# Feed-forward stage in one fused two-layer kernel: the output product and its copy placed between the second and third pair of gate products

## What was changed

The output product (`output`) and ScalarE's copy of it (`result`) are put elsewhere in a turn, and the banks are given out anew.

- TensorE: pairs 0 and 1 of the gate products, then the output product, then pairs 2 and 3. Before, all four pairs came first.
- The gate banks: pairs 0 and 1 and the output take banks 0 to 4 of the ring, which the turn before has used; pair 2 takes bank 5 and bank 0, pair 3 banks 1 and 2. The waits go with that: the output waits for the last hidden activation of the turn before (bank 4), the second products of pairs 2 and 3 and the first of pair 3 wait for SiLU and factor 0 and SiLU 1 of this turn, and the second hidden product's second block waits for the output's copy.
- ScalarE: the first upper part of the gate and the copy of the output come after factor 1, and no longer behind the last upper part.
- The output products of the last two sequences, after the last turn, keep the bank that they had.

```diff
-    z1_at = [ring[(2 * j) % RING] for j in range(NB)]
-    z2_at = [ring[(2 * j + 1) % RING] for j in range(NB)]
-    y_at = ring[8 % RING]
+    z1_at = [ring[i] for i in (0, 2, 5, 1)]
+    z2_at = [ring[i] for i in (1, 3, 0, 2)]
+    y_at, y_last = ring[4], ring[2]
...
         def batch(n):
...
             factor(s, 1)
+            gate_upper(s, 0)
+            if not (first or second):
+                result(s.back(2))
             silu(s, 2)
             factor(s, 2)
-            gate_upper(s, 0)
+            gate_upper(s, 1)
             silu(s, 3)
             factor(s, 3)
             serve(n, 1)
-            for j in range(1, NB):
-                gate_upper(s, j)
+            gate_upper(s, 2)
+            gate_upper(s, 3)
             if not last:
                 input_upper(s.back(-1))
-            if not (first or second):
-                result(s.back(2))
             serve(n, 2)
...
-        def gates(s):
-            pe.wait_ge(xh_ok, s.count(1, 1))
-            pe.wait_ge(xl_ok, s.count(1, 1))
-            for j in range(NB):
+        def gates(s, pair):
+            if pair == 0:
+                pe.wait_ge(xh_ok, s.count(1, 1))
+                pe.wait_ge(xl_ok, s.count(1, 1))
+            for j in (2 * pair, 2 * pair + 1):
                 if j == 0:
                     pe.wait_ge(e_ok, s.count(NB, NB))
-                    pe.wait_ge(a_ok, s.count(NB, NB))
-                elif j < NB - 1:
-                    pe.wait_ge(hh_ok, s.count(NB, 2 * j))
-                else:
-                    pe.wait_ge(a_ok, s.count(NB, NB + 1))
+                elif j == 1:
+                    pe.wait_ge(hh_ok, s.count(NB, 2))
+                elif j == 3:
+                    pe.wait_ge(b_ok, s.count(NB, NB + 1))
                 product(z1_at[j][:, :], [W1 + j], [x_h[:, :]], [x_l[:, :]], z1_mm)
                 if j < 2:
                     pe.wait_ge(hh_ok, s.count(NB, 2 * j + 1))
-                elif j < NB - 1:
-                    pe.wait_ge(b_ok, s.count(NB, 3))
                 else:
-                    pe.wait_ge(b_ok, s.count(NB, NB + 1))
+                    pe.wait_ge(a_ok, s.count(NB, NB + j - 1))
                 product(z2_at[j][:, :], [W2 + j], [x_h[:, :]], [x_l[:, :]], z2_mm)
...
         def batch(s, has_output=True, has_second=True):
-            gates(s)
+            gates(s, 0)
+            pe.wait_ge(hh_ok, s.count(NB, NB))
             if has_output:
-                pe.wait_ge(a_ok, s.count(NB, NB + 2))
                 output(s.back(2))
+            gates(s, 1)
             if has_second:
-                for o, (done, more) in enumerate(((b_ok, 2), (a_ok, 3), (b_ok, 3), (a_ok, 4))):
-                    pe.wait_ge(done, s.count(NB, NB + more))
+                for o, (done, count) in enumerate(((b_ok, s.count(NB, NB + 2)), (y_ok, s.count(1, 1)),
+                                                   (a_ok, s.count(NB, NB + 3)), (b_ok, s.count(NB, NB + 3)))):
+                    pe.wait_ge(done, count)
                     second(s.back(1), o)
             pe.wait_ge(a_ok, s.count(NB, 2 * NB))
+            first(s, 0)
             pe.wait_ge(b_ok, s.count(NB, 2 * NB))
-            first(s, 0)
-            pe.wait_ge(y_ok, s.count(1, 1))
             first(s, 1)
```

More of the change, by code:

```diff
@@ L920, in recur_and_second_layer, with y_bank @@
     ring = [banks[:, i, :] for i in (0, 1, 3, 2, 4, 5)]
-    z1_at = [ring[(2 * j) % RING] for j in range(NB)]
-    z2_at = [ring[(2 * j + 1) % RING] for j in range(NB)]
-    y_at = ring[8 % RING]
+    z1_at = [ring[i] for i in (0, 2, 5, 1)]
+    z2_at = [ring[i] for i in (1, 3, 0, 2)]
+    y_at, y_last = ring[4], ring[2]
+    def y_bank(q):
+        return y_last if q.turn is None and q.off >= SLOTS - 2 else y_at
     h2_at = [ring[(9 + o) % RING] for o in range(NB)]
@@ L1919, in result @@
             act.wait_ge(y_out, q.count(16, 16))
-            act.activation(y_t[:, :, :].rearrange("p t d -> p (t d)"), y_at[:, :], ACT.Copy).then_inc(y_ok, 1)
+            act.activation(y_t[:, :, :].rearrange("p t d -> p (t d)"), y_bank(q)[:, :], ACT.Copy).then_inc(y_ok, 1)
         def batch(n):
@@ L2298, in output @@
             pe.wait_ge(e_ok, q.count(NB, 3 * NB))
-            nc.tensor.matmul(y_at[:, :], c.one_rows[:, :], c.ob_rows[:, :, :].rearrange("p t d -> p (t d)"), start=True, stop=False)
+            y = y_bank(q)
+            nc.tensor.matmul(y[:, :], c.one_rows[:, :], c.ob_rows[:, :, :].rearrange("p t d -> p (t d)"), start=True, stop=False)
             for t in range(NT):
@@ L2302, in output @@
                 for k in range(NB):
-                    ins = nc.tensor.matmul(y_at[:, tokens], e_f[:, k, tokens], c.w3[:, k, :], start=False,
+                    ins = nc.tensor.matmul(y[:, tokens], e_f[:, k, tokens], c.w3[:, k, :], start=False,
                                            stop=t == NT - 1 and k == NB - 1)
@@ L2319, in lower_parts @@
                     if s.turn is None and s.off == 0:
-                        unread_products(h1_at[1], 4)
+                        unread_products(h1_at[3], 4)
                     pe.wait_ge(gl_ok, s.count(NB, k + 1))
```

## The computation

```python
xn = _layernorm(x, axis=-1)
x = x + _L0_attn_ref(xn, ...) + _L0_ffn_ref(xn, ...)      # first layer
...                                                       # then a second layer on the result

def _L0_ffn_ref(x, w1_w, w1_s, w2_w, w2_s, h1_w, h1_s, h2_w, h2_s, w3_w, w3_s):
    h = jax.nn.silu(_tlin(x, w1_w, w1_s)) * _tlin(x, w2_w, w2_s)      # 128 -> 512, twice: the gate products
    h = jax.nn.gelu(_tlin(h, h1_w, h1_s), approximate=False)          # 512 -> 512: first
    h = jax.nn.gelu(_tlin(h, h2_w, h2_s), approximate=False)          # 512 -> 512: second
    return _tlin(h, w3_w, w3_s)                                       # 512 -> 128: the output product
```

## Where the time went without the edit

| | |
|---|---|
| time, median of three runs | 816.92 us (811.57 to 817.61) |
| the profiled execution | 813.44 us, its span 811.7 us |
| TensorE matmul busy | 731.4 us (90%) |
| VectorE busy | 727.2 us (90%) |
| GpSimd busy | 644.1 us (79%) |
| ScalarE busy | 591.0 us (73%) |

### Its profile

How to read it: one execution, slowest core, us unless ns; L and a number is a source line. 1 busy time by engine, 2 the same in 40 slices (tenths; PEclk the granted TensorE clock), 3 DMA queues, 4 the chain that set the end, 5 groups by cost and what they waited for, 6 DMA issues and landing times.

```text
span 811.7 us, 13074 instructions
## 1 busy us (share of the span) xinstructions
PE 731.4 (90%) x3325; PEld 515.9 (64%) x3325; DVE 727.2 (90%) x2036; ACT 591.0 (73%) x1363; POOL 644.1 (79%) x640
## 2 busy tenths in 40 slices
PE   4979788699999999999999999986699999999998
PEld 2434344467787888778887788762356666666565
DVE  5979898899999999998998979996578888899887
ACT  7878776789778887887888788785565566666631
POOL 3767788697977897879888779766789778889873
PEclk9999999799999999999999999997999999999999
DMA  6678665600512416161151160510623202211001
GB/s 163 200 240 259 202 207 195 162 14 16 142 39 54 89 39 142 39 143 39 39 103 40 39 143 26 160 32 13 182 69 118 66 27 66 66 53 39 2 27 40
DMA packets 136073, 75.75 MB, mean 93 GB/s; under 512 B 74826, under 2 KB 118860, under 8 KB 136012
## 3 DMA queue, kind: packets, MB, share of 16 engines
q1 hardware_dynamic: 134956, 74.58, 32.9%
q10 hardware_dynamic: 1056, 0.52, 0.2%
HBM read 39.86 MB, written 33.55 MB: 90 GB/s over the span
## 4 chain that ended last, share of the span: by engine, by line
PE 61%; ACT 10%; POOL 4%; issue 3%; DVE 2%; POOLq 0%; DVEq 0%; ACTq 0%
PE f_ps L2266 15%; PE f_ps L2268 10%; PE f_ps L2402 7%; PE f_ps L2303 6%; PE f_ps L2403 6%; PE f_ps L2379 4%; PE f_ps L2273 4%; ACT L1896 2%; ACT f_a L1896 1%; PE r_rec L2431 1%; ACT f_hh L1911 1%; PE r_rec L2437 1%; ACT f_h L1910 1%; DVE l_qs L1321 1%; PE r_rec L2421 1%
## 5 line engine op out<-in xcount | busy, mean ns | idle before, releaser
L1646 POOL TENSOR_TENSOR l_kv<-l_qkv 128x1024 f32<-128x1024 f32 x64 | 124.9, 1956 | 21.6 <-PE f_ps L2403 19.6
L1247 DVE TENSOR_REDUCE r_rec<-r_pg 128x32 f32<-128x288 f32 x256 | 113.0, 441 | 0.6 <-ACT r_pg L1865 0.6
L1518 POOL TENSOR_TENSOR f_hl<-f_h,f_hh 128x512 fp32r<-128x512 f32 x64 | 82.1, 1311 | 33.1 <-ACT f_hh L1911 33.1
L1321 DVE TENSOR_TENSOR l_qs<-f_ps,l_qd 128x1024 f32<-128x1024 f32 x64 | 78.1, 1221 | 27.4 <-PE f_ps L2403 20.8
L1259 DVE TENSOR_REDUCE r_gain<-r_kw 128x64 f32<-128x256 f32 x256 | 102.3, 400 | 0.0
L2266 PE MATMUL f_ps<-f_hh,w_hi 128*128 128x512 f32 x256 | 101.2, 395 | 0.4 <-ACT f_b L1900 0.4
L2266 PE MATMUL f_ps<-f_gh,w_hi 128*128 128x512 f32 x256 | 100.0, 390 | 1.3 <-POOL f_gl L1518 1.2
L1526 POOL TENSOR_TENSOR f_g<-f_a,f_b 128x512 f32<-128x512 f32 x64 | 82.2, 1296 | 22.1 <-ACT f_b L1900 22.1
L1267 DVE SCALAR_TENSOR_TENSOR r_rec<-r_rec,lam,r_gain 128x64 f32<-128x64 f32 x256 | 70.1, 274 | 19.2 <-ACT r_w L1876 19.2
L1518 POOL TENSOR_TENSOR f_gl<-f_g,f_gh 128x512 fp32r<-128x512 f32 x64 | 82.2, 1297 | 4.8 <-ACT f_gh L1906 4.6
L1328 DVE TENSOR_REDUCE l_o_in<-l_qs 128x128 f32<-128x1024 f32 x64 | 77.2, 1211 | 0.6
(11 more groups left out here) (227 smaller groups left out, 2103.7 us busy)
## 6 DMA issues: line engine op xcount, KB each, us to landing
scratch_xnT<-p_xnT SPq DMA_DIRECT2D x16, 256.0 KB, 2.2
scratch_K<-p_kout SPq DMA_DIRECT2D x16, 256.0 KB, 2.4
scratch_fac<-p_fac SPq DMA_DIRECT2D x16, 256.0 KB, 2.0
scratch_R<-p_rr SPq DMA_DIRECT2D x16, 256.0 KB, 2.9
scratch_P<-p_pp SPq DMA_DIRECT2D x16, 256.0 KB, 2.3
first_x<-scratch_xnT SPq DMA_DIRECT2D x16, 256.0 KB, 3.5
first_xt<-in_L_attn_x_dram SPq DMA_DIRECT2D x16, 256.0 KB, 3.0
scratch_W<-r_w SPq DMA_DIRECT2D x16, 256.0 KB, 4.0
```

What stands on the lines that cost most here:

```text
L1247: dve.tensor_reduce(w_here(g, blk), pg[q][:, at, :, :, :].rearrange("p (v g) i k -> p v g i k", g=G)[:, :, g, :, :], AX.X, ALU.add).then_i ...
L1321: dve.tensor_tensor(qs[s % 2][:, :].rearrange("p (h v k) -> p h v k", h=H, k=DH), score_banks(s)[:, :, :].rearrange("p a (h v k) -> p (a h ...
L1518: pool.tensor_tensor(lower, full, upper.bitcast(F32), ALU.subtract).then_inc(done, 1)
L1646: pool.tensor_tensor(dst, k, v, ALU.mult).then_inc(kv_ok, 1)
```

## A guess before measuring

TensorE was taken to set the pace in the turns: 14 x 1.14 = 16 us saved, less about 0.5 us for the second turn and 2 us for saves and the second layer's start, net -13, from 816.9 to 804 us; 8 in 10 between 798 and 813.

## Measured

Run time went down by 2.6%.

The changed kernel takes 792.20 us, the median of four runs (791.82 to 794.45); the kernel before takes 814.75 us, now also the median of four (811.57 to 817.61). The ratio is 0.9738, with a 95% interval of 0.9714 to 0.9762: 22.5 us less, where 13 had been forecast.

A forecast was written before the change was run, and what follows sets the result against it.

The forecast's parts named there:

- what the output product covers: TensorE's turns: output product, about 3.5 us, before pairs 2 and 3 lets SiLU and factors finish, so neither pair should wait.
- the term of the sum: Feed-forward turns with an output: 0.79 us standing plus 0.35 us slower matmuls removed per turn, 14 x 1.14 = 16 us.
- what was taken off: Second turn, without output, loses about 0.5 us; saves waiting for VectorE and the second layer's start cost 2 us.
- The other side: ScalarE waits for GpSimd's gate, the copy comes late, second hidden product slips 1.5 us a turn: about 823 us; slower 0.05.
- The rival: Recurrence: ScalarE's new order makes saves sooner, so VectorE no longer waits for them and the time comes from there; no chance given.

## Review

### Why the mechanism was right and the gain was 22.5 us, not 13

**The cause.** The time came from TensorE's standing, once in each turn, for the bank that the turn's first SiLU reads. In the kernel before, TensorE waited 14.3 us for it in the 14 turns with an output product, in those turns of the changed kernel not at all, and the changed kernel with only that wait put back took 830.78 us where it takes 792.20 without. The turns of the two traces went from 23.54 us in the mean (function loads at 194.75 and 500.72 us, 13 turns apart) to 22.04 (195.57 and 482.10). From the first gate product to the last hidden activation the feed-forward took 370.2 us before (152.90 to 523.15) and 349.5 after (153.88 to 503.35), 20.8 less. The two profiled executions themselves are only 19.0 us apart (spans of 811.7 and 792.7 us), as the turns began 1.0 us later in the second and 0.8 us were lost behind them; the remaining 3.5 of the 22.5 us lie between these two executions and the medians, and no trace accounts for them.

**Right: what the output product covers.** It was forecast that the output product, about 3.5 us, would fill the time in which ScalarE changes its function and computes SiLU and factor 0 and 1, and that the copy would be done in time. In the trace after, the output runs from 307.08 to 310.57 us, the SiLU ends at 308.51 and the copy at 311.59, and TensorE stands for none of them. The load that changes the function takes 1.28 us in each of the rows shown, and the SiLU starts 0.01 us behind it (306.53 + 1.28 = 307.81, start at 307.82). The Trainium skill, page "ScalarE: Activation LUTs", section "What ACT_TABLE_LOAD costs", has about 1283 ns for this load, and the trace agrees; it adds a drain of about 1380 ns, 2.66 us in all for every change. The trace shows no such drain: from the end of the last hidden activation (305.83 + 0.68 = 306.51) to the start of the SiLU it has 1.31 us, and here this measured figure holds.

**Wrong: the term of the sum.** The forecast took one turn, of 23.12 us, for all 14: 0.79 us of standing (0.64 by the bracket of its row) and 0.35 us for slower matmuls behind it, so 1.14 us a turn or 16 us. For a turn like the sampled one that was right: 23.12 - 21.95 = 1.17 us. But six of the 14 turns were 24.0 us long: in them a save of the recurrence (0.39 us, and the laying of the next phase behind it) came between the last hidden activation and the SiLU, and TensorE stood 1.5 us. The list of waits that the forecast used had this in its columns: 14.3 us over 14 times is 1.02 us in the mean, with 1.5 as the longest, against the 0.64 of the sampled turn. The forecast took these 14.3 us for a part of its 16, though 14 waits of 0.64 come to 9.0 only. With the save moved behind the SiLU and nothing else changed, the kernel before took 809.39 us instead of 814.97. So about 5.6 us of the gain were these saves; the plain part is 14 x (23.12 - 21.95) = 16.4 us. Together 22.0. That this comes so near the 22.5 measured is in part chance: it leaves out that one turn of the changed kernel was 23.26 us long (output products at 217.94 and 241.20 us) and not 21.95, with a wait of 0.51 us for GpSimd in it; the traces have the 20.8 us above.

**Wrong: what was taken off.** From the 16 us 2.5 were subtracted, and the rest rounded to 13. The second turn, which has no output, was to lose 0.5 us, and became 0.3 us shorter (from 20.66 us, gate product to gate product, to 20.34). Saves that now wait for VectorE and the second layer's start were to cost 2 us. ScalarE does wait 5.0 us for VectorE in four places, the longest of 2.28 us just after the last turn; but the last hidden activation is 19.8 us earlier than before in the profiled executions, the first normalization behind that wait 19.0 us earlier, and the end 19.0. It cost 0.8 us, as in the same place the kernel before had waited 1.47 us for GpSimd.

**The other side.** The forecast's way to a slower kernel, the copy held up by GpSimd's gate, did not come: the gate's upper part ahead of the copy waited 0.23 us.

**The rival.** That VectorE's 19.2 us of waiting for saves disappeared is the result of shorter turns and not their cause. With a save made 3.7 us later in six turns the kernel before became faster (809.39 against 814.97 us), and with the wait for the SiLU put back into the changed kernel VectorE waited 33.9 us again.

**What bounds it now.** No single engine. Leaving out 2.0 us of matmuls in each turn of the changed kernel gave no time (797.12 us): TensorE then waited 14.2 us for GpSimd's low-order parts, and VectorE was busy for 358.0 of the 360 us from 150 to 510; leaving out part of the recurrence gave none either (793.21 us, VectorE idle for 32.7 us). Which of GpSimd and VectorE would stop the next change first was not separated.

### What to carry to other kernels

A stall that repeats is sized by the list of waits, total over count and longest beside the mean, and not by one iteration; where the longest is twice the sample, look for the iterations that have something extra in front of the releaser. Independent work of the waiting engine, of at least the length of the other engine's latency, is best put exactly where it waits, and banks are given out so that the products ahead of it need only what the turn before has released. When two chains run side by side, the chain that ended last doesn't tell how far behind the other is: shorten each alone, and if neither pays, the next gain probably needs both, which no run here tried.

### What the runs showed of the hardware

In the changed kernel with the wait put back, TensorE stood 2.37 or 2.38 us in six turns, each time after working without a pause through the turn before. In three of these the granted clock then fell from 1.00 to 0.50 (2.4 to 1.2 GHz), and the output product took 5.36 us in place of 3.73; in the other three it stayed at 1.00. It fell too after the one stand of 2.26 us, in the first turn with an output (product 5.03 us). After stands of 1.55 us (seven turns) it stayed each time, as after those of up to 1.5 us in the kernel before, at 1.00 in the mean from 190 to 500 us. The Trainium skill, page "TensorE: Matmul & The Clock Gate", in Part 1 on the clock gate, has the clock at one of two levels, half when idle and full when busy; the stretches here agree with the two levels, 0.50 and 1.00.
